# A two-layer Flamingo-style stack on eight cores: the opening, three gaps and the weight splits reordered

## The chip, the cores and the metric

One Trainium2 chip; the kernel runs on all 8 of its cores, each with its own share of the work and no exchange between them. The metric is device time in microseconds (us) of the slowest core. The engines are named as the profile names them: PE (TensorE, matmuls), PEld (its weight loads), DVE (VectorE), ACT (ScalarE), POOL (GpSimd), SP (SyncE, which here only issues DMAs).

## The reference

Batch 4, 512 tokens, width 512; the context has 512 positions of width 256.

```python
x = x + tanh(g_xattn[0]) * mamba(ctx, z=layernorm(x))         # L0 cross block
x = x + tanh(g_ffn[0])   * ffn_top1(layernorm(x))             # 2 experts, hidden 2048
x = x + tanh(g_xattn[1]) * attention(layernorm(x), ctx)       # 16 heads of 128
x = x + tanh(g_ffn[1])   * moe_top4(layernorm(x))             # 16 experts, inner 352

def mamba(c, z):                       # width 512, 16 states
    xc = causal_conv4(in_proj_w @ c)
    u  = silu(xc + conv_b)
    dt_lo, B, C = split(x_proj_w @ u)              # 16, 16, 16 rows
    delta = softplus(dt_proj_w @ dt_lo + dt_proj_b)
    state = exp(delta * A) * state + (delta * u) * B       # for each of 16 states, over time
    return (sum(state * C) + D * u) * silu(z)
def ffn_top1(x): a = square(where(h >= 0, h, 0.5 * h)), h = w_fc @ x; w_proj @ a, times the router's top weight
def attention(x, c): q, k = rmsnorm(x Wq) * gq, rmsnorm(c Wk) * gk; softmax(q k / sqrt(128)) (c Wv) Wo
```

## The kernel before, in words

**Share of a core.** Core c takes batch c//2 and half c%2 of its tokens: 256 tokens (HALF) as two tiles of 128 (TOK = 2). The scan needs all 512 context positions (T = 512); cores of the first half reorder them, and a flag (0 or 1) masks what must not count. Width 512 is four tiles of 128 channels (KD = 4).

**Split matmuls.** A float32 product is made of three passes on values rounded to fp32r: high times high, high times low, low times high (`passes`, `product`, L259 to L265). Each weight block ("front") of 128x1024 is loaded by SP into one of three raw buffers, rounded by ACT into `f_hi` (`front_high`, L740 to L744), and the rest is made by POOL into `f_lo` (`front_low`, L1358, or two `front_half`, L1364). There are two pairs `f_hi`/`f_lo`, used by turns; some fronts go to spare buffers (`SPARE`). `front_free` (L276) makes ACT wait until the last matmul that reads the old content is done. Second-layer weights ("backs") are rounded by ACT (`back_high`, L746 to L750) and DVE (`back_low`, L1021 to L1023).

**Stages, in order.** (1) Opening: in_proj in fp32 (PE L515), copy with padding (ACT `pad`, L789, L790), the four taps of the convolution on DVE (L1057, L1060), silu (ACT L795, L796), x_proj (PE L523), the result copied with DVE (L1071), dt_proj (PE L527), softplus as abs, exp, 1 + e, ln and exp(-ln) on ACT (L820 to L834), with the rounding of 1 + e corrected by DVE (L1081 to L1097), `delta_u` on POOL (L1402), D times u on PE (L533). (2) The scan over 16 states: for each state n DVE and POOL make the inputs (L1118, L1397), ACT the decays (L871), DVE four scans of 128x512 (L1130), POOL the product with the row of C (L1425), PE the sum in a bank (L552). Beside it PE projects the values and keys for the attention: 32 `kv_unit`s, of which `PER_STEP` says how many belong to each step; two remain for behind the scan (`late_units`). Each of 16 key units is followed by `key_squares` (L489). (3) x_mix and the first layernorm (`token_stats` L1027, `norm_tile` L1034, transposes PE L501, `xn_high` ACT L772, `norm_low` DVE L1039). (4) First expert stage: 32 hidden tiles; PE's order is hidden(t+2), project(t). For a tile ACT makes the leaky half (L897), `back_high`, and `a_hi` (L904, in the trace `k_parts`), DVE the square (L1166), `b_lo` (L1023) and `a_lo` (L1171). `front_high(FC_AT + t // 2 + 2)` stands in ACT's order at odd t; front FC_AT + m holds hidden tiles 2m and 2m + 1 (FC_AT is 8). At t = 0 ACT also makes RK, the keys' norms, which SP stores and loads again (`key_norms`) ahead of some fronts. (5) Second layernorm, queries, 16 heads in 4 groups: scores, softmax, transposes (L649), attend, out_project; the queries of the next group are made in the loop over heads. (6) Third layernorm and 44 expert tiles (`gate_up`, `down`). `keep_clock` issues matmuls without a use (L507) in the gaps.

**What sets the order.** Each engine's order of instructions is written out by hand; engines meet by semaphores alone, and the instructions of one engine run in order. The order of ACT in stage (4) is, per tile: L897, the front's high part if it has one, the back's high part, then L904. All DMAs of weights are in SP's one order.

Of the kernel before, what the change touches and what calls it, by code (L numbers as in the profile page):

```python
# [26 lines left out]
P = 128  # L27
# [67 lines left out]
def build_stack(nc, x_tok, x_nat, ctx_feat, first_flag, w_kv, w_fc, w_q, w_gu, w_back, in_proj, conv_w, x_proj, dt_proj,  # L95
                cols, router, gates, topk_idx, topk_w, out_att, out_moe):
    with ExitStack() as stack:
# [37 lines left out]
        first_b = sb("first_b", [P, KD])  # L135
# [24 lines left out]
        gq, gk = col[:, -2:-1], col[:, -1:]  # L160
# [28 lines left out]
        diag = arena[:, DIAG, :].rearrange("p (k q) -> p k q", k=KD)  # L189
        prod = [flat(PROD + 2 * j, 2).rearrange("p (k t) -> p k t", k=KD) for j in range(2)]  # L190
        SPARE = {2: (b_hi, b_lo), 3: (q_hi, q_lo), 6: (xn_hi, xn_lo)}
# [3 lines left out]
        s_nat, s_small, s_const = sem("x_nat_landed"), sem("small_columns_landed"), sem("x_proj_and_dt_proj_landed")  # L195
# [24 lines left out]
        s_in, s_inp, s_da, s_scan = sem("scan_inputs"), sem("scan_inputs_pool"), sem("decays"), sem("scanned")  # L220
        s_prod, s_yacc, s_yg, s_yt, s_x1 = (sem("state_times_c"), sem("y_summed"), sem("y_gated"), sem("y_transposed"),
# [98 lines left out]

        KV_UNITS = GROUPS * KV + HEADS
# [24 lines left out]
        def _(sp):  # L346
# [49 lines left out]
            sp.wait_ge(s_xds, 1)  # L396
# [69 lines left out]
        def _(pe):  # L466
            def kv_unit(u):

                i, r = u // KV, u % KV
                out = bank[KV_BANK + u % KV_BANKS]  # L470
                if r == 0:
                    pe.wait_ge(s_flo, i + 1)
                if u >= KV_BANKS:
# [37 lines left out]
            keep_clock(WARM_START, bank[7])  # L511
            for m in range(KD):
                for k in range(KC):
                    pe.wait_ge(s_ci[k], 32)
                    ins = pe.matmul(bank[m][:], unit(IN_W + k)[:, m * P:(m + 1) * P], unit(CTX_RAW + k), start=k == 0, stop=k == KC - 1)  # L515
                ins.then_inc(s_ip, 1)

            pe.wait_ge(s_cl, 1)
            kv_unit(0)
            pe.wait_ge(s_const, 16 * 2)  # L520
            for m in range(KD):
                pe.wait_ge(s_u, m + 1)
                ins = pe.matmul(bank[7][0:XD, :], xpw[:, m, :], unit(DU + m), start=m == 0, stop=m == KD - 1)  # L523
            ins.then_inc(s_xd, 1)
            pe.wait_ge(s_xds, 1)
            for m in range(KD):
                pe.matmul(bank[m][:], dtw[:, m * P:(m + 1) * P], xdb[0:RANK + 1], start=True, stop=True).then_inc(s_dt, 1)  # L527
            kv_units(range(1, 3))

            pe.wait_ge(s_diag, KD)  # L530
            for m in range(KD):
                pe.wait_ge(s_rl, m // PAIR + 1)
                pe.matmul(y_cols(m), diag[:, m, :], unit(DU + m)[:, HALF:T], start=m % PAIR == 0, stop=False).then_inc(s_dd, 1)  # L533

            def b_row(n):
                column = slice(RANK + 1 + n, RANK + 2 + n)
                if n == 0:
                    pe.wait_ge(s_rl, B_BANK + 1)
# [30 lines left out]
            kv_units(late_units[:2])  # L569
            for t in range(TOK):  # L570
# [969 lines left out]
```

## Time and profile before

| | |
|---|---|
| time of 2 runs, median (lowest to highest) | 593.13 us (588.54 to 597.72) |
| profiled execution | 591.29 us |
| span of its slowest core (4); all cores | 589.3 us; 578.7 to 589.3 |
| PE busy | 544.6 us, 92% |
| DVE busy | 419.5 us, 71% |
| POOL busy | 362.8 us, 62% |
| ACT busy | 345.3 us, 59% |
| stages on core 4 (us) | scan to 152; first experts 165.6 to 260.4; heads 283.4 to 388.5; last experts from 404 |
| DMA | 81.46 MB, mean 138 GB/s |

The time of the profiled execution is the span and about two microseconds around it. A group of the trace is one engine's instructions of one line; the bracket behind a row says how long the engine was idle before it and which instruction ended that. Busy shares are averages over stages with different limits, so the stages are read one by one.

### The profile page before, as it was taken

To read this page: it belongs to the slowest core of one execution; us is meant where nothing else is said; L and a number is where in the kernel's file an instruction comes from. 1 tells how busy PE (TensorE), PEld (TensorE's weight loads), DVE (VectorE), ACT (ScalarE), POOL (GpSimd) and SP (SyncE) were. 2 spreads that over 40 slices of the span, in tenths; PEclk is the share of its full clock that TensorE was granted. 3 is DMA by queue.
4 is the path that set the end of the run, shared out by engine and by line. 5 is a ranking of instruction groups with operands and counts; after the bars stand their busy time and mean duration, and the time that the engine had idled before them with its cause. 6 is when DMAs were issued, how large, how long until landed. Compare 5 with 4: busy or idle time off the path is not lost.

```text
span 589.3 us, 8785 instructions; the slowest of 8 cores (578.7 to 589.3 us)
## 1 busy us (share of the span) xinstructions
PE 544.6 (92%) x3006; PEld 428.5 (73%) x3006; DVE 419.5 (71%) x670; ACT 345.3 (59%) x666; POOL 362.8 (62%) x252
## 2 busy tenths in 40 slices
PE   6698889999799999888899998989999999999997
PEld 3255543343388897876688887868999999999996
DVE  1967999889578777874988878955655555655554
ACT  3677876767357464454576766645455555545451
POOL 1319988979355444534386858616767676776761
PEclk9958999999999999998999999999999999999999
DMA  6434345253346987660225242123545554655540
GB/s 206 156 47 76 79 131 114 57 125 55 108 142 190 242 224 241 180 221 30 74 72 159 70 165 76 68 72 118 194 158 211 180 190 166 212 182 167 191 143 36
DMA packets 26732, 81.46 MB, mean 138 GB/s; under 512 B 3537, under 2 KB 5729, under 8 KB 26562
## 3 DMA queue, kind: packets, MB, share of 16 engines
q1 hardware_dynamic: 25952, 80.74, 45.9%
q8 instruction: 24, 0.39, 0.3%
q10 hardware_dynamic: 738, 0.18, 0.1%
q14 instruction: 18, 0.15, 0.1%
HBM read 79.74 MB, written 1.16 MB: 137 GB/s over the span
## 4 chain that ended last, share of the span: by engine, by line
PE 43%; DVE 6%; issue 3%; ACT 2%; POOL 1%; DVEq 0%; ACTq 0%
PE bank L262 42%; PE bank L649 1%; DVE nb L1253 1%; DVE p_lo L1295 1%; DVE arena L1264 1%; DVE ssq_q L1230 0%; POOL f_lo L1369 0%; ACT p_hi L975 0%; POOL f_lo L1361 0%; DVE arena L1034 0%; DVE rr L1260 0%; DVE arena L1239 0%; PE bank L501 0%; DVE bn L1027 0%; ACT q_scale L935 0%
## 5 line engine op out<-in xcount | busy, mean ns | idle before, releaser
L1369 POOL TENSOR_TENSOR f_lo<-f_raw,f_hi 128x512 fp32r<-128x512 f32 x122 | 180.2, 1497 | 119.0 <-ACT f_hi L744 119.0
L262 PE MATMUL bank<-xn_hi,f_hi 128*128 128x256 f32 x480 | 135.9, 283 | 4.6 <-DVE xn_lo L1039 3.4
L262 PE MATMUL bank<-xn_hi,f_lo 128*128 128x256 f32 x480 | 135.8, 283 | 0.0
L262 PE MATMUL bank<-xn_lo,f_hi 128*128 128x256 f32 x480 | 135.8, 283 | 0.0
L262 PE MATMUL bank<-b_hi,k_parts 128*128 128x512 f32 x304 | 107.3, 394 | 6.4 <-DVE k_parts L1171 5.8
L1023 DVE TENSOR_TENSOR b_lo<-arena,b_hi 128x512 fp32r<-128x512 f32 x76 | 80.6, 1060 | 41.5 <-ACT b_hi L750 41.4
L262 PEld LDWEIGHTS bank<-xn_hi,f_hi 128*128 128x128 f32 x480 | 91.8, 191 | 9.1 <-DVE xn_lo L1039 3.9
L262 PEld LDWEIGHTS bank<-xn_lo,f_hi 128*128 128x128 f32 x480 | 91.8, 191 | 2.8
L262 PEld LDWEIGHTS bank<-xn_hi,f_lo 128*128 128x128 f32 x480 | 91.8, 191 | 0.0
L744 ACT ACTIVATE f_hi<-f_raw 128x1024 fp32r<-128x1024 f32 x73 | 76.4, 1053 | 10.2 <-DMA f_raw<-w_fc 10.1
L1130 DVE TENSOR_TENSOR_SCAN arena<-bank,arena 128x512 f32<-128x512 f32 x64 | 73.1, 1205 | 2.3 <-ACT bank L871 1.7
L262 PEld LDWEIGHTS bank<-b_hi,k_parts 128*128 128x128 f32 x304 | 57.4, 189 | 18.3 <-DVE b_lo L1023 7.7
L750 ACT ACTIVATE b_hi<-arena 128x512 fp32r<-128x512 f32 x92 | 57.8, 628 | 21.0 <-PE bank L262 9.3
L1005 ACT ACTIVATE arena<-bank 128x256 f32<-128x256 f32 x44 | 16.9, 384 | 84.1 <-PE bank L262 84.1
L262 PE MATMUL bank<-b_lo,k_parts 128*128 128x512 f32 x152 | 60.0, 395 | 0.0
L1335 DVE TENSOR_TENSOR bank<-bank,arena 128x256 f32<-128x256 f32 x44 | 19.0, 433 | 53.6 <-PE bank L262 48.8
L871 ACT ACTIVATE bank<-arena,neg_a 128x512 f32<-128x512 f32 x64 | 43.0, 690 | 17.9 <-DVE arena L1130 17.9
L1425 POOL TENSOR_TENSOR arena<-arena 128x512 f32<-128x512 f32 x32 | 40.2, 1275 | 7.3 <-DVE arena L1130 6.1
L1361 POOL TENSOR_TENSOR f_lo<-f_raw,f_hi 128x1024 fp32r<-128x1024 f32 x11 | 26.2, 2386 | 21.2 <-ACT f_hi L744 21.2
L1397 POOL TENSOR_TENSOR arena<-arena 128x1024 f32<-128x1024 f32 x15 | 35.6, 2371 | 0.9
L552 PE MATMUL bank<-arena,ident 128*128 128x512 f32 x64 | 32.8, 621 | 2.6 <-POOL arena L1425 2.3
L1442 POOL TENSOR_TENSOR v_parts<-values,v_parts 128x512 fp32r<-128x512 f32 x16 | 20.6, 1290 | 20.0 <-ACT v_parts L922 19.9
(196 smaller groups left out, 1060.7 us busy)
## 6 DMA issues: line engine op xcount, KB each, us to landing
arena<-w_back SPq DMA_DIRECT2D x46, 512.0 KB, 4.3
f_raw<-w_gu SPq DMA_DIRECT2D x44, 512.0 KB, 3.4
f_raw<-w_fc SPq DMA_DIRECT2D x16, 512.0 KB, 7.9
f_raw<-w_kv SPq DMA_DIRECT2D x8, 512.0 KB, 7.1
arena<-rk_dram SPq DMA_DIRECT2D x8, 512.0 KB, 8.5
f_raw<-w_q SPq DMA_DIRECT2D x8, 512.0 KB, 4.7
arena<-bc_dram SPq DMA_DIRECT2D x15, 256.0 KB, 5.9
arena<-bc_dram SPq DMA_DIRECT2D x16, 128.0 KB, 5.8
```

The source lines that it names most:

```text
L262: ins = pe.matmul(out, w, m, start=first and n == 0, stop=last and n == len(terms) - 1)
L552: pe.matmul(bank[Y_BANK + pair][:], ident[:], prod[n % 2][:, pair * PAIR:(pair + 1) * PAIR, :], start=False, stop=n == NS - 1)\
L744: act.activation(front_parts(i)[0][:], f_raw[:, i % RAWS, :], ACT.Copy).then_inc(s_fh, 1)
L750: act.activation(b_hi[:, i % 2, :], b_raw[i % 4], ACT.Copy).then_inc(s_bh, 1)
L871: act.activation(decays(r), unit(DELTA + m), ACT.Exp, scale=neg_a[:, m * NS + n:m * NS + n + 1]).then_inc(s_da, 1)
L1023: dve.tensor_tensor(b_lo[:, i % 2, :], b_raw[i % 4], b_hi[:, i % 2, :].bitcast(F32), ALU.subtract).then_inc(s_blo, 1)
L1130: dve.tensor_tensor_scan(state, decays(r), state, 0.0, ALU.mult, ALU.add).then_inc(s_scan, 1)
L1361: pool.tensor_tensor(lo[:], f_raw[:, i % RAWS, :], hi[:].bitcast(F32), ALU.subtract)\
L1369: ins = pool.tensor_tensor(lo[:, n], f_raw[:, i % RAWS, n], hi[:, n].bitcast(F32), ALU.subtract)
L1397: pool.tensor_tensor(units(STATE + KD * (j + 1) - k, k), units(DU + KD - k, k), rows, ALU.mult).then_inc(s_inp, 1)
L1425: pool.tensor_tensor(prod[n % 2][:, m:m + PAIR, :], units(STATE + KD * (n % 2) + m, PAIR)[:, :, HALF:T], rows, ALU.mult)\
L1442: pool.tensor_tensor(v_parts[:, 1, :, :], values[:, :, h * HD:(h + 1) * HD], v_parts[:, 0, :, :].bitcast(F32), ALU.subtract)\
```

## The change

Nothing of the mathematics changes but the form of softplus's correction and the place of some masks. By parts:

- **Opening.** One DMA brings all small columns. in_proj runs with the context half outermost and channel tiles in the order 0, 1, 3, 2. The padding copy is one instruction; the newest tap and the bias are ACT's (`current_tap`), the three earlier taps DVE's for tiles 0, 1, 2; tile 3's four taps are fp32 matmuls with diagonal matrices (`conv_diag`). A mask on three carry columns replaces the flag in pad and silu. The copy of x_proj's result is in two halves. dt_proj goes to banks 0, 2, 3, 4. exp(-ln) and its multiplication are dropped; 1 + e is made by POOL. kv units 0 to 2 stand behind dt_proj; D times u is done for pair 1 first, pair 0 behind kv units 0 and 1. `delta_u(3)` is DVE's, and the first scan inputs are shared by DVE and POOL.
- **Scan.** `PER_STEP` sums to 23 instead of 24, so three units are late; front 7's high part is at step 12, front 9's at step 15; the last pair of products is DVE's.
- **First gap.** Statistics, transposes and late units interleaved; hidden(0) starts with the passes on `xn_hi`.
- **First expert stage.** ACT's `front_high` stands at even t, up to fronts 24 and 25.
- **Second gap.** POOL waits for the normalised tiles before the low halves of fronts 26 and 27, which go to spare buffers; queries(0, 0) starts on `xn_hi`; queries(1, 0) and (1, 1) are made here instead of in the loop of heads and instead of `keep_clock`; scores(0) and normalise(0) go by tile; `attend` and the last out_project take their high passes first.
- **Third gap.** gate_up(0) starts with the passes on `xn_hi`.

```diff
@@ buffers of the fronts
-        SPARE = {2: (b_hi, b_lo), 3: (q_hi, q_lo), 6: (xn_hi, xn_lo)}
+        SPARE = {2: (b_hi, b_lo), 3: (q_hi, q_lo), 6: (xn_hi, xn_lo), FC_AT + 1: (q_hi, q_lo),
+                 Q_AT + 2: (p_hi, p_lo), Q_AT + 3: (b_hi, b_lo)}
@@ front_free
-            if i not in SPARE and i >= 2:
-                front_used(eng, {4: 0, 5: 1, 7: 5, 8: 4}.get(i, i - 2))
+            if i == Q_AT + 2:
+                eng.wait_ge(s_kv, KV_UNITS)
+            elif i == Q_AT + 3:
+                eng.wait_ge(s_pj, FFN_M)
+            elif i == FC_AT + 1:
+                front_used(eng, 3)
+            elif i not in SPARE and i >= 2:
+                front_used(eng, {4: 0, 5: 1, 7: 5, 8: 4, FC_AT + 3: 7, Q_AT + 4: Q_AT, Q_AT + 5: Q_AT + 1}.get(i, i - 2))
@@ scan
-        PER_STEP = [2, 2, 2, 2, 2, 1, 1, 2, 1, 2, 1, 1, 2, 1, 2, 0]
-        HIGH_AT = {0: 4, 1: 5, 4: 6, 11: 7, 14: 8}
+        PER_STEP = [2, 2, 2, 2, 2, 1, 1, 2, 1, 1, 2, 1, 1, 2, 1, 0]
+        HIGH_AT = {0: 4, 1: 5, 4: 6, 12: 7, 14: 8, 15: 9}
@@ PE, opening
+            for k in range(KC):
+                pe.wait_ge(s_ci[k], 32)
+                for m in PROJECTED:
+                    ins = pe.matmul(bank[m][:], unit(IN_W + k)[:, m * P:(m + 1) * P], unit(CTX_RAW + k), start=k == 0, stop=k == KC - 1)
...
+            for tap in range(TAPS):
+                ins = pe.matmul(bank[ON_PE][:], conv_diag[:, tap, :], xpad[:, ON_PE, tap:tap + T], start=tap == 0, stop=tap == TAPS - 1)
...
+            pe.wait_ge(s_diag, KD)
+            d_times_u(1)
             pe.wait_ge(s_cl, 1)
...
+            kv_units(range(2))
+            pe.wait_ge(s_rl, 1)
+            d_times_u(0)
+            kv_unit(2)
@@ PE, first gap
+                if t == 0:
+                    product(pe, out, [(w[:, c], xn_hi[:, k, :]) for k, c in enumerate(cuts) for w in (w_hi, w_lo)], last=False)
+                    pe.wait_ge(s_xl, TOK)
+                    product(pe, out, [(w_hi[:, c], xn_lo[:, k, :]) for k, c in enumerate(cuts)], first=False).then_inc(s_fc, 1)
@@ PE, second gap
-            keep_clock(WARM_QUERIES, bank[3])
+            queries(1, 0, bank[7])
             transpose_q(0, 1, bank[4])
-            keep_clock(WARM_QUERIES, bank[3])
-            scores(0)
+            scores(0, (0,))
+            queries(1, 1, bank[6], range(0, KD // 2))
+            scores(0, (1,))
+            queries(1, 1, bank[6], range(KD // 2, KD))
@@ ACT, softplus
-                    act.activation(bank[C_BANKS[m % 2]][:], unit(temps[m]), ACT.Identity, bias=one).then_inc(s_w, 1)
...
-                    act.activation(unit(temps[m] + 2), unit(temps[m] + 1), ACT.Exp, scale=-1.0).then_inc(s_inv, 1)
@@ ACT, first expert stage
-                if t % 2 == 1 and t // 2 + 2 < FC_FRONTS:
+                if t % 2 == 0 and t // 2 + 2 < FC_FRONTS + 2:
                     front_high(FC_AT + t // 2 + 2)
@@ ACT, second gap
-            front_high(Q_AT)
-            front_high(Q_AT + 1)
+            front_high(Q_AT + 2)
+            ln_rstd(1, 0)
+            front_high(Q_AT + 3)
+            ln_rstd(1, 1)
+            xn_high(1, 0, bank[4])
@@ DVE, end of the scan
+            dve.tensor_tensor(prod[(NS - 1) % 2][:, PAIR:, :], units(STATE + KD * ((NS - 1) % 2) + PAIR, PAIR)[:, :, HALF:T], rows, ALU.mult)\
+                .then_inc(s_plast, 1)
@@ POOL
+            for m in range(KD):
+                e, _, w = LOG_TEMPS[m]
+                pool.wait_ge(s_e, m + 1)
+                pool.tensor_scalar(unit(w), unit(e), 1.0, None, ALU.add).then_inc(s_w, 1)
...
-                pool.wait_ge(s_dd, m + 1)
+                pool.wait_ge(s_dd, (m + PAIR) % KD + 1)
...
-            front_low(Q_AT)
-            front_low(Q_AT + 1)
+            pool.wait_ge(s_xn, TOK + 1)
+            for i in range(Q_AT + 2, Q_AT + 4):
+                front_half(i, 0)
+                front_half(i, 1)
```

## Rows read from the trace of the kernel before

**Rows 1.** by stage, core 4: length, busy us (xcount), granted clock, DMA share, GB/s

```profile
28.00:41.00 13.00, 11.61 (x19) 5.96 (x19) 7.70 (x18) 9.08 (x19) 0.00 (x0) 0.51 0.45 78
...
165.60:260.40 94.80, 89.00 (x556) 79.59 (x555) 75.65 (x126) 54.81 (x115) 43.76 (x29) 1.00 0.75 214
260.40:283.40 23.00, 18.45 (x97) 14.83 (x95) 14.29 (x24) 9.41 (x21) 10.73 (x7) 0.93 0.30 94
283.40:388.50 105.10, 100.16 (x585) 83.13 (x585) 86.70 (x172) 74.36 (x169) 71.93 (x50) 1.00 0.27 91
...
404.00:582.00 178.00, 178.00 (x1256) 167.24 (x1255) 102.55 (x180) 91.33 (x165) 122.08 (x82) 1.00 0.52 175
```

**Rows 2.** timeline, opening: start us, us, engine line op [idle before <-releaser]

```profile
10.41 0.21 ACT L779 ACTIVATE gat<-gat 128x4 f32<-128x4 f32 x1 [5.46 <-DMA convw<-conv_w]
...
14.59 2.34 DVE L1060 SCALAR_TENSOR_TENSOR bank<-arena,convw,bank 128x512 f32<-128x512 f32 x3
...
29.50 7.19 PE L527 MATMUL bank<-arena,dtw 17*128 17x512 f32 x8 [1.39 <-DVE arena L1071]
...
38.03 1.29 DVE L1092 TENSOR_TENSOR bank<-bank,arena 128x512 f32<-128x512 f32 x2
...
45.48 2.56 POOL L1402 TENSOR_TENSOR arena<-arena 128x512 f32<-128x512 f32 x2 [0.33 <-DVE arena L1097]
...
56.24 2.54 POOL L1425 TENSOR_TENSOR arena<-arena 128x512 f32<-128x512 f32 x2
```

**Rows 3.** page, costliest groups, GpSimd's product with a C row

```profile
L1425 POOL TENSOR_TENSOR arena<-arena 128x512 f32<-128x512 f32 x32 | 40.2, 1275 | 7.3 <-DVE arena L1130 6.1
```

**Rows 4.** timeline, end of the scan

```profile
161.63 0.39 PE L262 MATMUL bank<-xn_hi,f_hi 128*128 128x256 f32 x1 [2.02 <-DVE xn_lo L1039]
```

**Rows 5.** timeline, first expert stage, the stall that front 12 makes

```profile
178.90 1.06 ACT L744 ACTIVATE f_hi<-f_raw 128x1024 fp32r<-128x1024 f32 x1 [1.23 <-DMA f_raw<-w_fc]
...
182.37 0.47 PE L262 MATMUL bank<-b_hi,k_parts 128*128 128x512 f32 x1 [0.92 <-DVE k_parts L1171]
```

**Rows 6.** timeline, first expert stage, an odd tile without a stall

```profile
206.70 0.40 PE L262 MATMUL bank<-b_hi,k_parts 128*128 128x512 f32 x1
...
206.90 0.38 ACT L897 ACTIVATE arena<-bank 128x256 f32<-128x256 f32 x1 [0.21 <-PE bank L262]
...
207.19 1.05 ACT L744 ACTIVATE f_hi<-f_raw 128x1024 fp32r<-128x1024 f32 x1
...
208.32 2.98 POOL L1369 TENSOR_TENSOR f_lo<-f_raw,f_hi 128x512 fp32r<-128x512 f32 x2 [1.92 <-ACT f_hi L744]
...
209.01 1.14 DVE L1023 TENSOR_TENSOR b_lo<-arena,b_hi 128x512 fp32r<-128x512 f32 x1 [0.79 <-ACT b_hi L750]
...
209.52 0.40 PE L262 MATMUL bank<-b_hi,k_parts 128*128 128x512 f32 x1
...
210.07 0.41 DVE L1171 TENSOR_TENSOR k_parts<-bank,k_parts 128x256 fp32r<-128x256 f32 x1
```

**Rows 7.** waits in 160:262 us: waited for, us in total, times, longest us

```profile
PE bank L262 <- DVE k_parts L1171: 5.8, 6, 1.6
...
ACT f_hi L744 <- DMA f_raw<-w_fc: 10.1, 5, 3.0
```

**Rows 8.** loads of w_fc in 160:262 us

```profile
DMA to landing us min/median/max: 5.4/7.8/10.5
```

**Rows 9.** timeline, second gap

```profile
257.71 0.69 DVE L1023 TENSOR_TENSOR b_lo<-arena,b_hi 128x512 fp32r<-128x512 f32 x1 [1.26 <-ACT b_hi L750]
...
258.97 4.71 POOL L1361 TENSOR_TENSOR f_lo<-f_raw,f_hi 128x1024 fp32r<-128x1024 f32 x2 [8.63 <-ACT f_hi L744]
...
262.27 1.69 DVE L1034 TENSOR_SCALAR arena<-x_residual,mv,rz 128x512 f32<-128x512 f32 x1
...
266.09 0.50 PE L262 MATMUL bank<-f_hi,xn_hi 128*128 128x512 f32 x1 [1.41 <-DVE xn_lo L1039]
```

**Rows 10.** timeline, third gap

```profile
396.02 0.38 PE L262 MATMUL bank<-xn_hi,f_hi 128*128 128x256 f32 x1 [1.41 <-DVE xn_lo L1039]
```

More of the change, by code:

```diff
@@ L524, in _ @@
[L524 to L533, printed above, removed]
+            for k in range(KC):
+                pe.wait_ge(s_ci[k], 32)
+                for m in PROJECTED:
+                    ins = pe.matmul(bank[m][:], unit(IN_W + k)[:, m * P:(m + 1) * P], unit(CTX_RAW + k), start=k == 0, stop=k == KC - 1)
+                    if k == KC - 1:
+                        ins.then_inc(s_ip, 1)
@@ new lines, in _, with d_times_u @@
+            ins.then_inc(s_xd, 1)
+            pe.wait_ge(s_xds, 2)
+            for m in range(KD):
+                pe.matmul(bank[DT_BANKS[m]][:], dtw[:, m * P:(m + 1) * P], xdb[0:RANK + 1], start=True, stop=True).then_inc(s_dt, 1)
+            def d_times_u(pair):
+                for m in range(pair * PAIR, (pair + 1) * PAIR):
+                    pe.matmul(y_cols(m), diag[:, m, :], unit(DU + m)[:, HALF:T], start=m % PAIR == 0, stop=False).then_inc(s_dd, 1)
+            pe.wait_ge(s_diag, KD)
@@ L616, in queries @@
                     i = Q_AT + 2 * g + k // 2
+                    w_hi, w_lo = front_parts(i)
                     w, tok = slice(k % 2 * DIM, (k % 2 + 1) * DIM), slice(t * P, (t + 1) * P)
                     pe.wait_ge(s_flo, i + 1)
-                    ins = product(pe, out[:], passes(xn_hi[:, k, tok], xn_lo[:, k, tok], f_hi[:, i % 2, w], f_lo[:, i % 2, w]),
+                    ins = product(pe, out[:], passes(xn_hi[:, k, tok], xn_lo[:, k, tok], w_hi[:, w], w_lo[:, w]),
                                   k == 0, k == KD - 1)
@@ L622, in queries, with first_queries @@
                     ins.then_inc(s_qp, 1)
+            def first_queries(out, ks, low):
+                for k in ks:
+                    i = Q_AT + k // 2
+                    w_hi, w_lo = front_parts(i)
+                    w = slice(k % 2 * DIM, (k % 2 + 1) * DIM)
+                    pe.wait_ge(s_flo, i + 1)
+                    if low:
+                        ins = product(pe, out[:], [(xn_lo[:, k, 0:P], w_hi[:, w])], False, k == KD - 1)
+                    else:
+                        ins = product(pe, out[:], [(xn_hi[:, k, 0:P], w_hi[:, w]), (xn_hi[:, k, 0:P], w_lo[:, w])], k == 0, False)
+                return ins
             def transpose_q(g, t, out):
@@ L685, in _ @@
                 more = g + 1 < GROUPS
-                if more and r == 0:
+                if more and r == 0 and g > 0:
                     queries(g + 1, 0, bank[7])
@@ L692, in _ @@
                 transpose_p(h)
-                if more and r == 1:
+                if more and r == 1 and g > 0:
                     pe.wait_ge(s_qraw, TOK * (g + 1) + 1)
@@ L715, in gate_up @@
                 for side in range(2):
-                    terms = []
-                    for k in range(KD):
-                        w = slice(side * DIM + k * P, side * DIM + (k + 1) * P)
-                        terms += passes(f_hi[:, j, w], f_lo[:, j, w], xn_hi[:, k, :], xn_lo[:, k, :])
-                    product(pe, bank[4 + t % 3][:, side * HALF:(side + 1) * HALF], terms).then_inc(s_gu, 1)
+                    out = bank[4 + t % 3][:, side * HALF:(side + 1) * HALF]
+                    cuts = [slice(side * DIM + k * P, side * DIM + (k + 1) * P) for k in range(KD)]
+                    if t == 0 and side == 0:
+                        product(pe, out, [(w[:, j, c], xn_hi[:, k, :]) for k, c in enumerate(cuts) for w in (f_hi, f_lo)], last=False)
+                        pe.wait_ge(s_xl, 3 * TOK)
+                        product(pe, out, [(f_hi[:, j, c], xn_lo[:, k, :]) for k, c in enumerate(cuts)], first=False).then_inc(s_gu, 1)
+                    else:
+                        terms = []
+                        for k, c in enumerate(cuts):
+                            terms += passes(f_hi[:, j, c], f_lo[:, j, c], xn_hi[:, k, :], xn_lo[:, k, :])
+                        product(pe, out, terms).then_inc(s_gu, 1)
             def down(t):
@@ L978, in _ @@
                         exponentials(h + 1, t)
-                if more and r < TOK:
+                if more and r < TOK and g > 0:
                     query_squares(g + 1, r)
@@ L1304, in _ @@
                     normalise(h + 1)
-                if more and r < TOK:
+                if more and r < TOK and g > 0:
                     query_sums(g + 1, r)
```

430 lines of the change are left out of this document (243 added, 187 removed).

## The prediction

> **What bounds the kernel now.** The profiled execution took 591.29 us (span 589.3 on core 4, the slowest); the sum is made against that time, which is 1.8 under the median of the runs, 593.13. I read the table by stage first [rows 1]. From 404 to 582 TensorE is busy in every microsecond, and nothing in that stretch is edited. The attention heads (283.4 to 388.5) leave it 4.9 us idle in 105.1, the first expert stage (165.6 to 260.4) 5.8 in 94.8, the gap between them 4.6 in 23.0. So an edit pays in the opening, in the scan, in the gaps, or it disturbs the expert stage. The timeline of the opening shows one chain of small steps, with the granted clock at 0.51 from 28 to 41 [rows 1, 2]. Behind it runs the scan of 16 steps, which is set by GpSimd: its 32 products had 7.3 us of idle time before them in all, 6.1 of it waiting for DVE's scan [rows 3]. A microsecond by which GpSimd's chain starts earlier is therefore one at the scan's end. In the expert stage each tile has its matmuls back to back, 2.82 us a tile (206.70 to 209.52) [rows 6]; all its idle time is 5.8 us in six waits for `k_parts` (`a_lo`, L1171), and behind those stand five waits of ScalarE for a front's DMA, 10.1 us [rows 7].
>
> **Opening.** Before: the columns arrive as four DMAs, the last at 10.41; DVE does four taps of each of four tiles, three of them in 2.34 us, so 16 taps of 0.78; x_proj ends, and dt_proj starts at 29.50 [rows 2]. After: DVE has three tiles of 2.34 = 7.0 us and the small masks, against 12.5, and the fourth tile costs TensorE eight fp32 records, about 0.43 to 0.9 us each by the dt_proj row (7.19 / 8 = 0.90 at the low clock). With the context half as outer loop only four of the matmuls are left when the second half lands, so the first tile comes up to 1.9 us later (two fp32 records at 0.9 more before it) and the last 1 to 2.6 earlier. I work out dt_proj's start at 25.0, or up to 27.7 if the low clock comes earlier. Softplus loses a step of 1.3 us for two tiles on DVE (L1092) and two on ScalarE; w = e + 1 goes to GpSimd, which has nothing to do before delta_u. Its price there is not in the trace: between 0 and 1.3 us a tile (the products of 128x512 are 1.28 [rows 2, 3]); I take 1.3, the nearest, and it runs beside ScalarE's logarithm, so at most 0.6 a pair shows. A new wait stands against this: `delta_u(0)` needs `d_times_u` of pair 0, which TensorE now does behind kv units 0 and 1. With 12 matmuls of 0.235 us (a tile of 2.82 holds the columns of 12 such [rows 6]), or twice that at half clock, this makes GpSimd's three delta_u end at 41 (full clock) to 43.5 (half), where the last of four ended at 48.04 [rows 2]. After that GpSimd has 8.4 us of work before its first product (half of scan_inputs(0), the low half of x_dbl, scan_inputs(1), front 3) against 8.2. So the product at 56.24 moves to 49.5 to 52; DMA rows and DVE's scan, which must also be earlier, can take some of it. **Taken: -5.5, bounds -3 and -9.**
>
> **Scan's end.** The last pair of products goes to DVE: one of 1.28 less on GpSimd in series, one of about 1.2 on DVE beside it; all but 0.3 is given back by DVE's queue. **-0.3.** Front 7 one step later: GpSimd does the same work in the same chain, 0.
>
> **Gap 1.** hidden(0) waited 2.02 us for `xn_lo` [rows 4]. It now starts on `xn_hi`, but a third kv unit and its key squares (six matmuls of 0.235 are 1.4, two fp32 records at full clock 0.9, with their handovers 2.6 us) come out of the scan into this gap. 2.6 - 2.0 = **+0.6**.
>
> **First expert stage.** This is the large term, and it is against the change. ScalarE's `front_high` for front 10+k moves from tile 2k+1 to tile 2k. It writes the buffer that hidden(2k+1) still reads, and `front_free` makes it wait for that, with `back_high(2k)` and `a_hi(2k)` queued behind it on ScalarE, and DVE's `b_lo` and `k_parts` behind those; project(2k) needs them. Before, the same wait was over when the instruction came up (tile 2k+1), and the tile it delayed, 2k+1, was due one tile later. Hidden(2k+1) ends as project(2k-1) starts, at 206.70 in the rows; ScalarE sees it 0.20 later [rows 6]. From the start of `front_high` to the project that waits for its chain it is 182.37 - 178.90 = 3.47 us [rows 5]; 3.29 where it hid nothing (207.19 to 210.07 + 0.41) [rows 6]. So project(2k) can start 3.67 after project(2k-1); it was due after 2.82. That is 0.85 (bound 0.65) a pair. It applies for k = 0 (0.95, first tile), 3 to 14 (12 x 0.85 = 10.2), and at tile 30, where no hidden stands between the two projects and only half a tile, 1.41, covers: 2.3. k = 1 is free, as front 11 takes front 7's buffer. Sum 13.4.
> Tile 4 is worse: front 12's DMA is queued behind the key norms' DMAs, which wait for RK, which now stands behind the late `front_high(10)`. Front 12 landed at 178.90 [rows 5]; RK comes one tile's 2.8 us later, which gives 181.7, its chain 185.15, and it holds project(4), not project(5), which puts project(5) 5.6 later than at 182.37, 5.3 beyond what gap 1 brought. The waits of before, 5.8, are inside the new ones: minus 5.8. Later fronts: from a raw buffer coming free to a landing in time there are now about 7.8 us, and a landing takes 5.4 to 10.5, 7.8 in the median [rows 8], with waits up to 3.0 seen even with the old slack [rows 7]: +3 (0 to +8). **13.4 + 5.3 - 5.8 + 3 = +16, bounds 0 and +22**: zero if ScalarE were early enough to absorb it, which the order of its queue speaks against.
> A row on the chain's length: `b_lo` takes 1.14 us beside GpSimd's `f_lo` (208.32 for 2.98) [rows 6] and 0.69 at 257.71 with GpSimd idle [rows 9]. In the new order the two run side by side again.
> The Trainium skill ("SBUF — State Buffer", section "Who interferes with whom") says that DVE and GpSimd share a port pair which the one that starts first holds for its whole instruction. The trace agrees in direction (1.69 for `L1034` beside `f_lo` at 262.27). By the skill's rule every pair keeps the longer `b_lo`; without it a pair would lose 0.4 us rather than 0.85, and the forecast would be 5 us lower.
>
> **Gap 2 and group 0.** GpSimd's `f_lo` of 4.71 us held DVE's `norm_tile` (1.69) [rows 9]; the low halves now wait for it, about 1.15 back. The first queries start on `xn_hi` (1.41 was waited for `xn_lo` [rows 9]). Against that `xn_high(1,0)` stands behind `front_high(27)`, whose DMA is issued only near the end of the expert stage. Queries(1,0) and (1,1) take the place of clock-keeping matmuls; (1,1), 12 matmuls of 0.235 = 2.8 us, leaves the loop of heads, where TensorE is busy 100.16 of 105.1. The gap's 4.6 us idle is the ceiling for the first part. **-4, bounds -2 and -7.**
>
> **Gap 3.** gate_up(0) starts on `xn_hi`: its wait of 1.41 [rows 10] gives 0.65, the last out_project 0.1. **-0.75.**
>
> **Sum**: -5.5 - 0.3 + 0.6 + 16 - 4 - 0.75 = +6.05; 591.29 + 6 = **597.3**.
>
> **Rivals.**
> A (the forecast): the expert stage pays for the even-tile wait. For: the buffer's last reader is one tile later than the new place, for 14 pairs. Against: none of these waits is in the trace of before. 0.6; own range 590 to 605.
> B: ScalarE's chain is absorbed, the expert stage costs nothing, and the rest counts: 591.29 - 9.95 = 581.3; down to 576 if the old 5.8 of waits goes too. For: fronts 24 and 25 are ready earlier, and a third spare pair of buffers exists. Against: the order 2k, 2k+1. 0.27, half of it under 581.3.
> C, on the slow side: the fronts' DMAs, issued only when ScalarE has read a raw buffer, now slip with every wait of it. In the rows ScalarE waited up to 3.0 us for one [rows 7]; landings at the slow end, 10.5 against the 7.8 allowed [rows 8], on two or three fronts cost about 6.4 rather than 3. It decides if, besides, the low clock of rows 1 comes to lie on the new PE-bound opening (kv units ahead of d_times_u), leaving it -3, and gap 2 keeps -2: 597.3 + 3.4 + 2.5 + 2 = 605.2. 0.13.
> D: `front_high(27)`'s DMA holds gap 2, which then gains nothing, within A: 601.
>
> **Chances.** 2% is 11.9 us of 593.13, about what a measurement can tell: faster means under 581.3, slower over 605.0. Faster 0.16 (half of B and a little of A), same 0.69, slower 0.15. The range leaves out the better part of B's low half and C's tail: 579 to 606.
>
> **What would show it.** In the changed profile: `front_high` on ScalarE waiting for TensorE (`L262`) at even tiles, and PE waiting for `k_parts` some 13 times for 0.6 to 1.0 us, 13 to 20 us in all; project starts alternating 2.8 and 3.7 apart; dt_proj at 25 to 27; the first product at 49.5 to 52; the first head's transposes 2 to 3 sooner after the expert stage's end. If the waits for `k_parts` stay under 6 us, A is wrong and the time is B's.

## The result, and the profile after

The changed kernel takes 606.21 us (median of 11 runs, 604.06 to 611.83) where the kernel before, on the same chip, takes 589.87 us (10 runs). The ratio is 1.030, with a 95% interval of 1.026 to 1.034: 3% slower, 16.3 us by the medians. (The median of before in the prediction, 593.13, came from two runs.) The forecast was 597.3, in a range of 579 to 606, with 0.15 on slower by over 2%. It was wrong: the time lies just outside the range and on the side that had the smallest chance.

The changed kernel's span by core (the first of these is its slowest):

```profile
core 0: 602.4 us, clock 0.974
...
core 7: 595.6 us, clock 0.977
```

The waits of TensorE over the whole span on core 0 (waited for: us in total, times, longest us), and those of ScalarE in 158:272 us. They stand against [rows 7] (core 4), 5.8 us in six and 10.1 us in five; on core 0 of the kernel before they were 2.8 in four and 3.2 in three:

```profile
PE bank L272 <- DVE k_parts L1280: 16.5, 16, 4.8
PE bank L272 <- ACT xn_hi L854: 4.9, 3, 3.5
```

```profile
ACT f_hi L826 <- PE bank L272: 27.6, 14, 4.1
...
ACT f_hi L826 <- DMA f_raw<-w_fc: 5.8, 1, 5.8
```

A table of the stages shows where the time is. Each figure is the median over the eight cores of the distance between two rows of the timelines (first product on GpSimd, end of the last scan instruction on DVE, first x_mix, first matmul of hidden(0), first of project(0), the last expert's first addition to the residual, the attention's, the last DVE instruction):

| stage | before | after | difference |
|---|---|---|---|
| start to GpSimd's first product | 56.0 | 51.6 | -4.4 |
| to the end of the last scan | 89.7 | 91.2 | +1.5 |
| to x_mix | 4.2 | 4.8 | +0.7 |
| to hidden(0) | 8.3 | 9.4 | +1.1 |
| to project(0) | 5.6 | 7.8 | +2.3 |
| to the end of the expert stage | 90.0 | 105.2 | +15.2 |
| second gap and heads | 128.8 | 129.9 | +1.1 |
| third gap and last experts | 197.3 | 196.6 | -0.7 |

Of the opening's 4.4 us there are 2.9 left at the last scan, 2.2 at x_mix and 1.1 at hidden(0); the expert stage loses 15 to 16; and the second gap, which was to give 4, gives nothing.

**The expert stage.** One pair of tiles on core 0 (timeline: start us, us, engine, line, operation, [idle before <-releaser]), to be read against [rows 6]:

```profile
240.82 0.40 PE L272 MATMUL bank<-b_hi,k_parts 128*128 128x512 f32 x1
...
241.08 1.06 ACT L826 ACTIVATE f_hi<-f_raw 128x1024 fp32r<-128x1024 f32 x1 [2.26 <-PE bank L272]
242.04 0.62 ACT L832 ACTIVATE b_hi<-arena 128x512 fp32r<-128x512 f32 x1
242.22 2.99 POOL L1480 TENSOR_TENSOR f_lo<-f_raw,f_hi 128x512 fp32r<-128x512 f32 x2 [3.63 <-ACT f_hi L826]
242.56 0.36 ACT L984 ACTIVATE k_parts<-bank 128x256 fp32r<-128x256 f32 x1
242.69 1.38 DVE L1107 TENSOR_TENSOR b_lo<-arena,b_hi 128x512 fp32r<-128x512 f32 x1 [1.10 <-ACT b_hi L832]
...
243.99 0.41 DVE L1280 TENSOR_TENSOR k_parts<-bank,k_parts 128x256 fp32r<-128x256 f32 x1
...
244.55 0.47 PE L272 MATMUL bank<-b_hi,k_parts 128*128 128x512 f32 x1 [0.75 <-DVE k_parts L1280]
```

`project(2k-1)` starts at 240.82, ScalarE is released 0.26 later by hidden(2k+1), and 3.47 us after that `project(2k)` starts: 3.73 instead of 2.82. The row's bracket shows 0.75 of it; the rest lies in the matmuls around the wait (the first one takes 0.47 instead of 0.40). The distances between the starts of successive projects on this core run 3.72, 2.88, 3.73, 2.88, ... over 24 tiles: 6.61 a pair against 5.64.

Front 12 is the long wait, as on [rows 5]:

```profile
179.21 1.06 ACT L826 ACTIVATE f_hi<-f_raw 128x1024 fp32r<-128x1024 f32 x1 [5.84 <-DMA f_raw<-w_fc]
...
182.64 0.76 PE L272 MATMUL bank<-b_hi,k_parts 128*128 128x512 f32 x1 [4.84 <-DVE k_parts L1280]
```

And what follows on the same core, in a table by stretch (length; busy us and count of PE, PEld, DVE, ACT, POOL; granted clock; DMA share; GB/s):

```profile
175.00:180.00 5.00, 2.81 (x18) 2.34 (x17) 0.00 (x0) 0.79 (x1) 0.00 (x0) 1.00 0.96 337
180.00:185.00 5.00, 2.36 (x6) 1.91 (x7) 4.18 (x8) 2.50 (x7) 2.95 (x2) 0.65 0.05 21
185.00:190.00 5.00, 5.00 (x25) 4.59 (x24) 1.20 (x4) 1.80 (x4) 0.67 (x1) 0.67 0.60 210
```

Behind 4.84 us of waiting the two stretches have a granted clock of 0.65 and 0.67, so part of each at the lower level (1.2 GHz). It happens on cores 0, 2, 3 and 4 (longest wait 4.2 to 6.0, project(0) to the stage's end 106.6 to 110.5) and hardly on 1, 5, 6 and 7 (longest wait 2.1 to 2.9, stage 102.1 to 103.8).

**The second gap.** Core 7's timeline:

```profile
270.05 1.06 ACT L826 ACTIVATE b_hi<-f_raw 128x1024 fp32r<-128x1024 f32 x1 [3.48 <-DMA f_raw<-w_q]
271.01 0.28 ACT L848 ACTIVATE rz<-mv,consts 128x1 f32<-128x1 f32 x1
271.32 0.20 ACT L850 ACTIVATE rz<-rz 128x1 f32<-128x1 f32 x1
271.43 0.58 ACT L854 ACTIVATE xn_hi<-bank 128x512 fp32r<-128x512 f32 x1
```

```profile
272.06 0.79 PE L272 MATMUL bank<-f_hi,xn_hi 128*128 128x512 f32 x1 [4.13 <-ACT xn_hi L854]
```

`xn_high(1, 0)` (271.43) had nothing to wait for but its place behind front 27's `front_high` and that front's DMA. The stretches around it, again by stage:

```profile
268.00:272.00 4.00, 0.00 (x0) 0.00 (x0) 0.03 (x1) 1.92 (x5) 2.60 (x3) 0.84 0.62 208
272.00:276.00 4.00, 3.94 (x10) 3.06 (x11) 2.26 (x3) 0.53 (x2) 3.31 (x4) 0.50 0.45 154
```

TensorE idles for four microseconds and then runs the first queries with a granted clock of 0.50, the lower level. In [rows 9] the same matmul had waited 1.41.

### The profile page after: what moved, and what is told of

It reads as the page before. It is cut to its first block, busy times and chain, and to the rows that moved or that the text cites. A ratio compares the mean times of both kernels' runs of the same rounds, so it can differ in the third digit from the quotient of the medians.

```text
span 602.4 us, 8765 instructions; the slowest of 8 cores (595.6 to 602.4 us)
## 1 busy us (share of the span) xinstructions
PE 549.2 (91%) x2998; PEld 433.4 (72%) x2998; DVE 419.1 (70%) x668; ACT 339.1 (56%) x653; POOL 373.3 (62%) x260
## 4 chain that ended last, share of the span: by engine, by line
PE 59%; DVE 20%; issue 8%; ACT 7%; DMA 4%; POOL 1%; SPq 0%; ACTq 0%; DVEq 0%; POOLq 0%
PE bank L272 51%; DVE arena L1232 5%; DVE b_lo L1107 4%; PE bank L508 2%; DMA f_raw<-w_fc 2%; ACT b_hi L832 2%; PE bank L584 2%; ACT bank L953 1%; ACT f_hi L826 1%; DVE bank L1150 1%; PE bank L534 1%; DVE p_lo L1406 1%; DMA f_raw<-w_q 1%; PE bank L705 1%; DVE k_parts L1280 1%
## 5 line engine op out<-in xcount | busy, mean ns | idle before, releaser
L1480 POOL TENSOR_TENSOR f_lo<-f_raw,f_hi 128x512 fp32r<-128x512 f32 x124 | 183.0, 1495 | 141.7 <-ACT f_hi L826 141.7
L272 PE MATMUL bank<-xn_hi,f_hi 128*128 128x256 f32 x472 | 133.8, 284 | 2.5 <-ACT xn_hi L854 1.4
L272 PE MATMUL bank<-xn_hi,f_lo 128*128 128x256 f32 x472 | 133.7, 284 | 0.0
L272 PE MATMUL bank<-xn_lo,f_hi 128*128 128x256 f32 x472 | 132.9, 284 | 0.0
L272 PE MATMUL bank<-b_hi,k_parts 128*128 128x512 f32 x304 | 109.4, 401 | 17.1 <-DVE k_parts L1280 16.5
L1107 DVE TENSOR_TENSOR b_lo<-arena,b_hi 128x512 fp32r<-128x512 f32 x76 | 83.2, 1095 | 58.9 <-ACT b_hi L832 58.8
L272 PEld LDWEIGHTS bank<-xn_hi,f_hi 128*128 128x128 f32 x472 | 90.7, 192 | 7.1 <-ACT xn_hi L854 1.8
L272 PEld LDWEIGHTS bank<-xn_lo,f_hi 128*128 128x128 f32 x472 | 90.3, 192 | 2.9
L826 ACT ACTIVATE f_hi<-f_raw 128x1024 fp32r<-128x1024 f32 x70 | 73.6, 1056 | 33.4 <-PE bank L272 27.6
L953 ACT ACTIVATE bank<-arena,neg_a 128x512 f32<-128x512 f32 x64 | 43.0, 690 | 15.5 <-DVE arena L1232 15.5
L1513 POOL TENSOR_TENSOR arena<-arena 128x1024 f32<-128x1024 f32 x16 | 38.0, 2372 | 1.5 <-DVE arena L1210 0.7
L1558 POOL TENSOR_TENSOR k_parts<-keys,k_parts 128x512 fp32r<-128x512 f32 x16 | 20.6, 1290 | 19.5 <-DVE k_parts L1333 19.5
```

The lines of the kernel that those rows point to most:

```text
L272: ins = pe.matmul(out, w, m, start=first and n == 0, stop=last and n == len(terms) - 1)
L826: act.activation(front_parts(i)[0][:], f_raw[:, i % RAWS, :], ACT.Copy).then_inc(s_fh, 1)
L953: act.activation(decays(r), unit(DELTA + m), ACT.Exp, scale=neg_a[:, m * NS + n:m * NS + n + 1]).then_inc(s_da, 1)
L1107: dve.tensor_tensor(b_lo[:, i % 2, :], b_raw[i % 4], b_hi[:, i % 2, :].bitcast(F32), ALU.subtract).then_inc(s_blo, 1)
L1480: ins = pool.tensor_tensor(lo[:, n], f_raw[:, i % RAWS, n], hi[:, n].bitcast(F32), ALU.subtract)
L1513: pool.tensor_tensor(units(STATE + KD * (j + 1) - k, k), units(DU + KD - k, k), rows, ALU.mult).then_inc(s_inp, 1)
```

## The experiments

Ten runs: 1 to 4 on one chip, 5 to 8 on a second, 9 and 10 on a third. The kernel before took 599.58, 599.19 and 593.03 us there. On the first of these chips TensorE's granted clock in the scan was 0.81 on most cores in most kernels, which makes the scan 7 to 8 us longer whatever the kernel; stages are therefore compared over cores of the same clock, and totals only as ratios to the kernel before on the same chip. Where a time was expected in microseconds, it was worked out for a chip on which the kernel before takes about 590.

**1. `front_high` at odd tiles in the changed kernel.**

```diff
-                if t % 2 == 0 and t // 2 + 2 < FC_FRONTS + 2:
+                if t % 2 == 1 and t // 2 + 2 < FC_FRONTS + 2:
                     front_high(FC_AT + t // 2 + 2)
```

> The changed kernel with one edit: in the first expert stage ScalarE's front_high stands at odd tiles again, as before (up to fronts 24 and 25). Theory A (at even tiles it waits for hidden(2k+1), the buffer's last reader, and a_hi(2k) is queued behind it): the wait of ScalarE for PE at front_high goes from 27.6 us in 14 places to under 3, the waits of PE for k_parts from 16.5 us in 16 to under 6, the stage (first x_mix to last expert's x_res) from about 123 to 104 to 107, and the time from 606.2 to 587 to 592. Rival B (the stage is long because front 12 lands late and the fronts' DMAs slip, and because TensorE's clock falls in the first gap): the order on ScalarE matters little, the time stays at 600 or more.

Measured: 600.60 us, ratio to the kernel before 1.0017 (0.9988 to 1.0047), where the changed kernel has 1.030. First x_mix to the stage's end: 106.8 to 110.3 on all eight cores (before 101.2 to 106.6, after 118.3 to 126.8). The waits on core 1 in 155:275 us:

```profile
ACT f_hi L826 <- DMA f_raw<-w_fc: 6.8, 6, 2.5
```

```profile
PE bank L272 <- DVE k_parts L1280: 6.1, 8, 1.6
```

ScalarE no longer waits for TensorE at `front_high` at all, and the waits for `k_parts` are 2.4 to 6.1 us. The successive projects on core 0 are 2.8 to 2.9 apart but for a few places. Theory A holds; rival B, by which the DMAs and the clock made the stage long, falls. By the ratios (1.030 to 1.002) the one edit is worth 2.8% of the time, nearly the whole loss; those are two chips, but on this one run 4, which differs from the changed kernel in one place of the second gap, has 1.034. The stage expected at 104 to 107 came out at 107 to 110.

**2. `front_high` at even tiles, but behind `a_hi(2k)`.**

```diff
-                if t % 2 == 0 and t // 2 + 2 < FC_FRONTS + 2:
-                    front_high(FC_AT + t // 2 + 2)
                 back_high(t)
...
                 act.activation(a_hi[t % 2], hidden_cols(t), ACT.Copy).then_inc(s_ah, 1)
+                if t % 2 == 0 and t // 2 + 2 < FC_FRONTS + 2:
+                    front_high(FC_AT + t // 2 + 2)
```

> The changed kernel with front_high kept at even tiles but behind a_hi(2k) instead of ahead of back_high(2k). If it is the queue position that costs (what stands behind the waiting instruction), the waits of PE for k_parts fall to 2 to 6 us as at odd tiles although ScalarE still waits for the same matmuls, and the time is 585 to 592, perhaps 1 to 3 under the odd order since fronts 26 and 27 can be loaded earlier. If the wait for the buffer itself is what costs, it stays within 4 us of 606.

Measured: 605.70 us against 599.58 (1.010 by the medians, no interval). On cores 0, 1, 5, 6 and 7 the stage is 108.5 to 111.7 with 3.7 to 6.1 us of waits for `k_parts`: as at odd tiles. On cores 2, 3 and 4 it is 115.8 to 116.6; there the granted clock was 0.81, 0.81 and 0.95 in its second half, against 1.00 on the others, and the waits are 5.4 to 7.4. That fits the theory that the queue position is what costs. The expectation's other half missed: ScalarE did not "still wait for the same matmuls", it waits 1.0 to 4.6 us instead of 25, since by the time `a_hi(2k)` is made hidden(2k+1) is nearly done. That makes the experiment weaker than meant: the wait went together with what stood behind it, so the two are not separated. The expected gain over the odd order did not come.

**3. The kernel before with the even tiles alone.**

```diff
-                if t % 2 == 1 and t // 2 + 2 < FC_FRONTS:
+                if t % 2 == 0 and t // 2 + 2 < FC_FRONTS:
```

> The kernel before with only that one edit: front_high at even instead of odd tiles. Theory A: 15 waits of about 0.85 us and the late front 12 also here, less the 5.8 of before: +12 to +19, so 602 to 609. Rival B (DMA slip and clock caused by the other parts of the change): within 4 us of the kernel before.

Measured: 612.89 us against 599.58, +13.3 (1.022). On core 0 the distances between projects are 3.72, 2.88, 3.73, 2.89, ... from the second tile on; project(0) to the end takes 99.5 to 103.5 where the kernel before has 87.3 to 92.7, hidden(0) to project(0) 7.8 to 9.7 instead of 5.6. The waits on core 1 in 155:275 us:

```profile
PE bank L262 <- DVE k_parts L1171: 15.0, 16, 2.8
```

The cost does not need any other part of the change. Undone it takes some 17 us away (2.8%), done alone it adds 13.3, with four runs and no interval. What shows of the difference is the long wait for front 12: 4.2 to 6.0 us on four cores of the changed kernel, 2.8 at most here.

**4. `xn_high(1, 0)` ahead of front 27 in the second gap.**

```diff
             ln_rstd(1, 0)
-            front_high(Q_AT + 3)
+            xn_high(1, 0, bank[4])
             ln_rstd(1, 1)
-            xn_high(1, 0, bank[4])
+            front_high(Q_AT + 3)
```

> The changed kernel with one edit in the second gap: ScalarE makes xn_high(1, 0) and ln_rstd(1, 1) ahead of front_high of front 27. Theory D (the first queries wait for xn_high queued behind a DMA that has not landed; PE waited 3.5 to 4.1 us for xn_hi on the cores looked at, 1.0 on core 4): the wait falls under 1 us and the time by 2 to 4, to 602 to 604. Rival: the first queries need front 27's low half as well, so the wait only moves to it: time within 1 us of the changed kernel.

Measured: 619.94 us, ratio 1.034 (1.029 to 1.039): as a total no gain is seen. The cost shows by stage. On cores 0, 1, 4, 5, 6 and 7 the gap with the heads is 125.5 to 127.3 us, where the changed kernel has 126.4 to 132.2 and the kernel before 128.1 to 129.7. PE's wait for `xn_hi` is 0.7 us on all eight cores. Core 0's, in 280:410 us:

```profile
PE bank L272 <- ACT xn_hi L854: 0.7, 1, 0.7
```

On cores 2 and 3, the slowest, the stage took 132 at a clock of 0.78 in its first 35 us, and the total is theirs. Theory D holds for the stage (-3 to -4 us); what it is worth in the whole time no run shows by itself. The next ones all contain it, and their stage takes 125.4 to 127.0.

**5. Both edits.**

> The changed kernel with both edits: front_high at odd tiles and, in the second gap, xn_high(1, 0) ahead of front 27's front_high. If the two costs are separate, the stage of the second gap and the heads (last expert's x_res to the attention's x_res) is 125.5 to 127.5 us instead of about 130, the first expert stage 105 to 110, and the ratio to the kernel before 0.990 to 0.997. Rival: with front_high at odd tiles front 27's DMA starts still later and the first queries wait for its low half; then the ratio stays at 1.00.

Measured: 595.64 us against 599.19; ratio 1.0035 (0.994 to 1.013), outside the 0.990 to 0.997 expected and too wide to decide between it and the rival's 1.00. The stages decide: 104.8 to 109.9 from x_mix (89.7 to 93.7 from project(0)) and 125.6 to 127.0 for gap and heads, both as expected. The two costs are separate, and the rival falls.

**6. And the kv units as before: 24 within the scan, two behind it.**

```diff
-        PER_STEP = [2, 2, 2, 2, 2, 1, 1, 2, 1, 1, 2, 1, 1, 2, 1, 0]
+        PER_STEP = [2, 2, 2, 2, 2, 1, 1, 2, 1, 2, 1, 1, 2, 1, 2, 0]
...
             kv_unit(late_units[0])
             key_squares(late_units[0] - first_key - 1)
-            kv_unit(late_units[1])
             transpose_xn(0, 0, bank[2])
-            key_squares(late_units[1] - first_key - 1)
-            kv_unit(late_units[2])
+            kv_unit(late_units[1])
             transpose_xn(0, 1, bank[3])
```

> The same kernel with the kv units as before: 24 in the steps of the scan, two behind it. Theory E (the unit taken out of steps 9 to 14 leaves PE idle at the scan's end, the granted clock falls there, and the unit with its squares then lies in the gap): from the last scan to hidden(2) the stage is 1.5 to 3 us shorter, the clock of the 5 us around the last sum at 0.9 or more instead of 0.5 to 0.7, ratio 0.003 to 0.005 under the kernel with both edits. Rival: in step 14 the unit delays the scan itself (ScalarE's decays stand behind its copy) and it comes out the same within 1 us.

Measured: 587.42 us against 599.19, ratio 0.9939 (0.9900 to 0.9978). On the six cores at full clock the last scan to x_mix takes 3.7 (4.6 on one) instead of 4.3 to 5.1, and x_mix to hidden(0) 6.3 to 6.4 instead of 8.4 to 10.1. The granted clock in 140:145 us is 1.00 on these six. From last scan to hidden(0) that is 10.0 to 11.0 instead of 12.7 to 15.2, more than the 1.5 to 3 expected, and the ratio fell by 0.0096 instead of 0.003 to 0.005. The scan is not longer, as the rival had it, but shorter: its last step takes 5.7 us on five of the six (6.3 on the other), where it took 8.0 or more with three late units.

**7. Sixteen idle matmuls ahead of the last sum (with the two edits, three late units).**

```diff
+            pe.wait_ge(s_in, NS)
+            keep_clock(16, bank[B_BANK])
             sum_states(NS - 1)
```

> The kernel with both edits, and 16 matmuls without a use on PE ahead of the last sum of states, where it was idle for 2.9 us. If the low clock behind that idle stretch is what costs, the last sum (1.6 + 2.1 us for four matmul records) goes back to 1.1 + 1.1 and the transposes from 2.0 to 1.1, 1 to 3 us in all with the kv units behind them; if the clock fell for another reason, nothing changes.

Measured: 594.33 us against 599.19 (four runs, no interval). The last sum on core 7 of the changed kernel, and the clock of that stretch:

```profile
140.49 1.61 PE L584 MATMUL bank<-arena,ident 128*128 128x512 f32 x2 [2.91 <-POOL arena L1543]
...
142.26 2.08 PE L584 MATMUL bank<-arena,ident 128*128 128x512 f32 x2 [0.16 <-DVE arena L1239]
```

```profile
140.00:145.00 5.00, 3.69 (x4) 0.80 (x4) 3.55 (x7) 0.00 (x0) 4.55 (x4) 0.66 0.00 0
```

The same on core 7 of this run:

```profile
144.78 1.02 PE L584 MATMUL bank<-arena,ident 128*128 128x512 f32 x2
146.06 1.12 PE L584 MATMUL bank<-arena,ident 128*128 128x512 f32 x2 [0.26 <-DVE arena L1241]
```

```profile
140.00:145.00 5.00, 5.00 (x37) 4.26 (x36) 4.45 (x4) 3.31 (x5) 3.25 (x3) 1.00 0.00 2
```

With the idle stretch filled the clock stays at its upper level: scan to x_mix 3.7 on all eight cores, x_mix to hidden(0) 8.4 on all eight. So the low clock costs 0.6 to 1.4 at the sum and up to 1.8 behind it (run 5 against this one), and the unit itself, with its key squares, 2.0 (8.4 against 6.4 of run 6). Both go with taking one kv unit out of the scan's last steps.

**8. The last pair of products on GpSimd again.**

> The kernel with both edits, with the last pair of products on GpSimd again. By the prediction's term the move to DVE was worth 0.3 us; so +0.3 here, between -0.5 (the pair on DVE delays its next step, y gated, by 0.85) and +1.3 (GpSimd's low half of a front lies between). Either way no more than 1.3 us between the last scan and the first x_mix.

Measured: 593.93 us against 599.19, ratio 1.0039 (0.9976 to 1.0101). The scan to x_mix takes 5.5 to 5.6 on all cores, against 4.3 to 5.1 in run 5: the move to DVE is worth 0.5 to 1.2 us, more than the 0.3 taken and within the 1.3 expected at most.

**9. Run 6's kernel again, in five rounds.**

> The kernel of the sixth run once more, in five rounds: front_high at odd tiles, xn_high(1, 0) ahead of front 27, 24 kv units in the scan's steps. By the stages of its undisturbed cores (end at 570 to 576 where the kernel before has 576 to 587) the ratio should be 0.985 to 0.992; if the 0.994 measured was its true value, 0.992 to 0.997.

Measured: 584.76 us against 593.03, ratio 0.9888 (0.9862 to 0.9913). That is the 0.985 to 0.992 expected from the stages. This version beats the kernel before by 1.1% and, by the two ratios, the changed kernel by about 4%. On core 0 in 145:270 us:

```profile
PE bank L272 <- DVE k_parts L1278: 3.2, 4, 1.2
PE bank L272 <- ACT xn_hi L852: 1.4, 2, 0.7
```

**10. The same with `front_high` at even tiles behind `a_hi`.**

> The same kernel with front_high at even tiles behind a_hi. If the buffer's wait costs nothing once nothing urgent is queued behind it, the expert stage is the same within 1.5 us (90.7 from the first project to its end) and the ratio within 0.003 of the other; fronts 26 and 27, loaded a tile earlier, may give 0.5 to 1 us in the second gap. Rival: prelu of the odd tile, now 1.05 us later, is felt: +0.5 a pair, +7.

Measured: 587.54 us, ratio 0.9923 (0.9895 to 0.9950). The expert stage from project(0) takes 92.8 to 97.8 us, median 95.3, against 93.7 to 96.1, median 94.8, in run 9: the same within 1.5, and the rival with +7 falls. (Both are longer than 90.7, at a granted clock of 0.87 to 0.95 in most of the stage.) The gap with the heads is 125.5 to 126.9 against 125.5 to 126.6, so the earlier fronts give nothing. The medians are 2.8 us apart, the ratios 0.0035, and the intervals just overlap. In the two profiles this excess is not in the expert stage but ahead of it, in the scan (93.3 against 90.3 from first product to last scan), which the edit does not touch; it stays unexplained. ScalarE's waits for TensorE at `b_hi` are alike too: 13.3 us in 14 places on core 0, 14.9 in 16 in run 9.

## Why the prediction was wrong

**Expert stage, right in mechanism, in its size partly by luck.** The waits were forecast at even tiles with 0.85 us a pair, 13.4 us in 14 places; there are 16 waits for `k_parts`, and the pace shows 0.97 a pair (6.61 - 5.64), the 0.1 more lying in the matmuls around each wait. Project(0) was to be 0.95 later and is 1.1 later (7.8 against 6.7 from hidden(0) in run 1). Front 12 was to land at 181.7 and free project(4) at 185.15; on core 0 it was 179.2 and 182.64, as project(0) came 0.9 sooner than on the core of [rows 5] and the key norms ahead of it landed in 5.8 us in the median instead of 8.5: 7.81 from project to project, where 2.82 + 5.3 was meant. The +16 came out at +15.2 and 1.1 for project(0). But several terms were off, and they cancel. The +3 for later fronts hardly shows: ScalarE waits for a front's DMA only once on core 0, at front 12 (three and four times on cores 3 and 2). The end of the stage was to lose 2.3 and lost 1.0 (two distances of 3.3 us). In their place, on cores 0, 2, 3 and 4, stands the low clock behind the wait for front 12, which the sum did not have: on core 0 the next tile takes 5.25 us, on core 1 2.90. On the four cores without it the stage is 12 to 14 us longer than the median before, on the other four 17 to 21.

**Opening, right in mechanism, a little large.** dt_proj starts at 26.24 (25 to 27 forecast), GpSimd's third delta_u ends at 43.3 (41 to 43.5), the first product is at 52.19 (49.5 to 52):

```profile
29.63 2.95 POOL L1504 TENSOR_SCALAR arena<-arena 128x512 f32<-128x512 f32 x2 [0.74 <-ACT arena L908]
...
52.19 2.53 POOL L1543 TENSOR_TENSOR arena<-arena 128x512 f32<-128x512 f32 x2
```

The median gain is 4.4 rather than 5.5. The price of w = e + 1 on GpSimd was bounded at 1.3 us by the two-input products; it took 1.48 in the first pair and 1.76 in the second, outside that bound.

**Scan's end, wrong.** The term was -0.3; from the first product to x_mix the kernel loses 2.2. DVE's last pair is worth 0.5 to 1.2 by run 8. But TensorE idles 2.9 us ahead of the last sum and the clock falls; run 7 shows what that costs. I had costed the kv unit that leaves the scan only as work in the gap and not as cover that kept TensorE busy. The scan itself is 1.5 us longer by the medians (90.0 to 92.0 against 88.8 to 91.6, so the ranges overlap). On core 7 its last step waits:

```profile
134.05 0.60 ACT L843 ACTIVATE arena<-bank 128x512 f32<-128x512 f32 x1 [2.28 <-PE bank L508]
134.54 0.59 ACT L844 ACTIVATE keys<-bank 128x512 f32<-128x512 f32 x1
135.02 1.06 ACT L826 ACTIVATE f_hi<-f_raw 128x1024 fp32r<-128x1024 f32 x1
135.96 1.30 ACT L953 ACTIVATE bank<-arena,neg_a 128x512 f32<-128x512 f32 x2
```

```profile
136.76 4.57 DVE L1232 TENSOR_TENSOR_SCAN arena<-bank,arena 128x512 f32<-128x512 f32 x4 [2.37 <-ACT bank L953]
```

With the new `PER_STEP` the copy of a kv unit and front 8's high part stand on ScalarE ahead of the last step's decays (L953). The last step takes 8.0 to 9.1 us on all cores, where the kernel before has 5.7 to 6.0; of three steps with about 7.1 one has gone in exchange, so some 0.9 of the 1.5 is here. With the old `PER_STEP` (run 6) the last step is at 5.7 again on five of the six cores at full clock. What remains is in the second step (7.2 to 8.5 against 5.9 to 7.6), and no run separates that.

**First gap, mis-sized.** +0.6 was taken; x_mix to hidden(0) is +1.1, and of the +2.3 to project(0) 1.1 belongs to the second key squares (6.7 against 5.6 in run 1), which makes 2.2. At full clock the stretch from x_mix to project(0) takes 13.8 us before, 13.1 with two late units in the new order (run 6) and 15.1 with three (run 7). So the unit with its squares costs 2.0, not 2.6, but the new order gives back only 0.8 where the sum had credited the whole 2.0 us of idle time in [rows 4], as one pair of key squares moves behind hidden(0). The low clock behind the scan's end adds the last 1.0 (9.4 against 8.4 of run 7).

**Second gap, the step that failed.** -4 was taken, +1.1 came. The sentence that `xn_high(1, 0)` stands behind `front_high(27)` was there, with its price in rival D (4 us), but it was charged at nothing in the sum. PE's wait for `xn_hi` is 2.1 to 4.1 us on seven cores, 1.0 on core 4, and the half clock after it costs again. With that one instruction ahead (runs 4 to 10) the stage takes 125.4 to 127.3 on the undisturbed cores, in the medians 2 to 3 us under the kernel before; without it run 1 has 128.9 to 132.2. So about 4 of the 5 us that this term was off are the wait and what follows it, and about 1 is an over-large gain from the other edits.

**Third gap.** -0.75 forecast, -0.7 measured.

Put together: 1.1 (opening) + 2.5 (scan's end) + 1.6 (first gap) + 5.1 (second gap) are the 10 us by which the sum of +6 fell short of +16. The decisive mechanism, the even tiles, was named and priced. Rival C named the time (605.2) but by other causes: not late fronts and a weak opening, but one instruction's place in the second gap (about 4 us) and the kv unit taken out of the scan's last steps (about 4 us at the scan's end and in the first gap) carried the time past 605.

## What to carry to other kernels

When an instruction that may wait is moved earlier on an in-order engine, compare the moment at which its last reader is done with the due time of everything queued behind it, not with its own. An instruction that waits for a DMA belongs behind every short step that the critical engine waits for. A unit of work taken away beside a serial chain is also cover: if TensorE has a few microseconds with nothing there, the work that follows may run at half clock. And idle time that a reordering closes is credited by the length of the whole stretch, not by the idle time itself: 2.0 us of it gave 0.8 here, as other work moved behind it.

## What the runs showed of the hardware

- TensorE's granted clock fell to 0.50 to 0.67 in the stretches right behind idle times of 2.9, 4.1 and 4.8 us, at three places of the changed kernel, and stayed at 1.00 where 32 short matmul records filled the first of them (run 7). Between its two levels that is the lower one for all or part of the stretch.
- A 128x512 addition of a constant on GpSimd took 1.49 us with DVE idle for its first two thirds, longer than the 1.28 of a two-input product of the same size. The Trainium skill ("GPSIMD Engine Reference", section 3.1) names 769 ns, measured, as the best case for 512 elements in a tight loop without data-dependent branching. This instruction took about twice that, so the best case is no estimate for it.
- DVE's `b_lo` took 1.37 us in nearly every pair on core 0 beside GpSimd's `f_lo` (2.98 for two), and 0.68 in most of the tiles between. The Trainium skill ("SBUF — State Buffer", section "Who interferes with whom") states that a DVE instruction with two SBUF inputs contends with a GpSimd instruction that reads SBUF. The trace agrees with that.
